# A selective-scan kernel on one Trainium2 core: one pass of the softplus moved from ScalarE to VectorE

## The chip, the core and the metric

One Trainium2 chip, one of its cores. A core has TensorE (matrix products and transposes into PSUM), VectorE, ScalarE, GpSimd and SyncE (which here issues the DMAs of the scan). In the rows of a profile they are PE (and PEld for its weight loads), DVE, ACT, POOL and SP. Each takes its own instructions in order, and they wait for each other on semaphores. The metric is the time of one execution on the device, in microseconds.

## What is computed

The program is a stack of four layers over a 4x96x64x64 input. The first two layers are convolution blocks that hold a selective state-space scan (SS2D), the other two are attention and feed-forward layers. The change touches only the scan, so this is the part of the reference to look at:

```python
delta = jax.nn.softplus(jnp.einsum('bkrl,kdr->bkdl', dt, dtproj_w) + dtproj_b[None, :, :, None])
A = -jnp.exp(A_logs)

def step(h, t):
    u_t, d_t, b_t, c_t = t
    h = jnp.exp(d_t[..., None] * A) * h + (d_t * u_t)[..., None] * b_t[:, :, None, :]
    return (h, jnp.einsum('bkdn,bkn->bkd', h, c_t))
```

There are 4 images, 4 directions, 192 channels, 16 states, and a sequence of L = 4096 positions in the first layer and 1024 in the second.

## The kernel before

`scan_phase` runs once for each of the two layers. The work is cut into chunks of 1024 positions of one image and one direction: 64 chunks in the first scan (NCH = 4 to a sequence) and 16 in the second (NCH = 1). Directions come in pairs, a forward (d = 0) and a reverse (d = 1) one (`chunks`). A chunk has STEPS = 24 steps: 8 pairs of states by 3 groups of 64 channels, so that one step is a scan of 128 partitions (2 states x 64 channels) over 1024 positions.

Each engine has a function `unit` with a hand-written loop over the 24 steps, and what is not a part of the step itself is put behind a step by tables at the top (SOFT_AT, LOW_AT, DU_AT, DUT_AT, DELTA_AT, X_AT, Y_AT). The chunk that is prepared in this way is one or two ahead.

- TensorE waits at step i for scan i (`scan_done`), then fills `ps_b` for step i + 2 by eight transposes (`fill_b`, L348); `ps_b` has two halves, so the fill of step i + 2 goes where scan i has read. Then it adds up the outputs of step i - 5 (`add_y`, L356) and does what stands behind that step: turning B (`turn_b`, L385), turning delta*u (`turn_du`, L394 and L395, at steps 1, 3, 6 and 8), the sums that make delta (`step_sum`, L379 to L381, at 11, 13 and 16), the product that goes into the softplus (`step_product`, L368 and L370, at 18, 20 and 22), and in a reverse chunk the forward result (`add_yfwd`, L364, at 21).
- ScalarE waits at step i for scan i, makes exp(delta*A) for step i + 4 (`exp_step`, L485), drains what TensorE has put into `ps_x` and `ps_y` (L491, L492, L514, L518, L524, L538), makes three or four outer products (`outer_part`, L531), and runs the passes of the softplus.
- VectorE waits for the fill of its step, for nine of the 24 steps multiplies `ps_b` in place (L632), and scans (`tensor_tensor_scan`, L640) from `dA` and `ps_b` into `h`, a ring of six.
- GpSimd copies the carries of two scans (L676), multiplies each scan by C into `hc` (L682), and behind step 6 and step 18 runs `make_low` (L655) and `make_du` (L660).
- SyncE issues all loads and stores of a chunk in `turn`, with waits on the progress of the other engines.

The softplus is log(1 + exp(-|x|)) + max(x, 0), with a correction that gives back what 1 + exp(-|x|) loses by rounding. `soft_in` puts max(x, 0) into `rl` and |x| into `low` from `ps_x`. `soft_step` then has four passes of 128x1536 on ScalarE, behind steps 0, 3, 6 and 8: `ex` = exp(-low) (L501), `lnx` = ex + 1 (L504), `low` = lnx - 1 (L507), `lnx` = Ln(lnx) in place (L509). GpSimd's `make_low` waits for the third and makes low = ex - low. TensorE's `step_sum` adds lnx, low and rl at step 11 and later. The first two chunks are prepared ahead of the loops, with the same helpers in a row.

Of the kernel before, what the change touches and what calls it, by code (L numbers as in the profile page):

```python
# [33 lines left out]
X_AT = (18, 20, 22)  # L34
YFWD_AT = 21
Y_AT = (2, 3, 5)
SOFT_AT = (0, 3, 6, 8)
LOW_AT, DU_AT = 6, 18
AUX = 11

F32 = mybir.dt.float32
# [3 lines left out]
ALU = mybir.AluOpType  # L45
ACT = mybir.ActivationFunctionType
# [3 lines left out]
def scan_phase(nc, tag, L, dram):  # L50
# [9 lines left out]
    with ExitStack() as ctx:  # L60
        def sb(name, shape, dt=F32):
            return ctx.enter_context(nc.sbuf_tensor(f"{tag}_{name}", shape, dt))

        def sem(name):
            return nc.alloc_semaphore(f"{tag}_{name}")
# [13 lines left out]
        lnx = sb("lnx", [P, PACK])  # L79
        low = sb("low", [P, PACK])  # L80
# [38 lines left out]
        y_evacuated = sem("y_evacuated")  # L119
        soft_act = sem("soft_act")  # L120
        ln1_done = sem("ln1_done")
        prep_step = sem("prep_step")
        mark = sem("mark")

# [8 lines left out]
        def slot(pair):  # L133

            return (0, 2, 0, 1, 3, 1, 3, 2)[pair]

        def chunks(eng, run):

            with eng.Fori(0, 2 * B) as R:
                for d in range(2):  # L140
                    if BC:
                        with eng.Fori(0, NCH // 2) as c2:
                            for u in range(2):
                                run(R * 8 + d * 4 + c2 * 2 + u, R * 4, d, u, c2 * 2 + u)
                    else:
                        run(R * 2 + d, R, d, d, None)

        with nc.Block() as block:
# [191 lines left out]
            def _(pe):  # L340
# [32 lines left out]
                def step_sum(W, k):  # L373

                    part = slice(k * MM, (k + 1) * MM)
                    if k == 0:
                        pe.wait_ge(soft_act, W * 4 + 4)
                        wait_alone(pe, prep_step, W * 2 + 1, mark)
                    pe.matmul(ps_x[:, :], ident[:, :], lnx[:, part], start=True, stop=False)  # L379
                    pe.matmul(ps_x[:, :], ident[:, :], low[:, part], start=False, stop=False)  # L380
                    pe.matmul(ps_x[:, :], ident[:, :], rl[:, part], start=False, stop=True).then_inc(aux_filled, 1)  # L381
# [92 lines left out]
            def _(act):  # L474
# [17 lines left out]
                    act.activation(low[:, part], ps_x[:, :], ACT.Abs, bias=dtb[:, k // 2:k // 2 + 1]).then_inc(aux_drained, 1)  # L492

                def soft_step(k, at, W, freed=None):
                    done = W * 4
                    if k == 0:
                        act.wait_ge(aux_drained, at + 3)
                        if freed is not None:
                            act.wait_ge(prep_step, freed[0])
                            act.wait_ge(delta_stored, freed[1])  # L500
                        act.activation(ex[:, :], low[:, :], ACT.Exp, scale=-1.0).then_inc(soft_act, 1)  # L501
                    elif k == 1:
                        act.wait_ge(soft_act, done + 1)
                        act.activation(lnx[:, :], ex[:, :], ACT.Identity, bias=1.0).then_inc(soft_act, 1)  # L504
                    elif k == 2:
                        act.wait_ge(soft_act, done + 2)
                        act.activation(low[:, :], lnx[:, :], ACT.Identity, bias=-1.0).then_inc(soft_act, 1)  # L507
                    else:
                        act.activation(lnx[:, :], lnx[:, :], ACT.Ln).then_inc(soft_act, 1)  # L509

                def drain_delta(at, k):
# [33 lines left out]
                act.wait_ge(ln1_done, 2)  # L545
                for k in range(3):
                    soft_in(0, k)
                for k in range(4):
                    soft_step(k, 0, 0)
                for k in range(3):  # L550
                    drain_delta(3, k)
# [9 lines left out]
                for W in (1, 2):  # L561
                    act.wait_ge(prep_step, 2 * W - 1)
                    act.wait_ge(dt_loaded, 96 * (W + 1))
                    for k in range(3):
                        soft_in(5 + 6 * W, k)
                    if W == 1:
                        for k in range(4):
                            soft_step(k, 11, 1, (2, 48))
                        for k in range(3):
                            drain_delta(14, k)  # L570

                def unit(U, V, d, parity, c):
                    at = U * AUX + AUX0
                    for i in range(STEPS):
# [25 lines left out]
                        while n0 < n1:  # L600
# [7 lines left out]
                            n0 = n0 + k1 - k0  # L608
                        if i in SOFT_AT:
                            soft_step(SOFT_AT.index(i), U * AUX + (AUX0 - 3), U + 2, (U * 2 + PREP0, U * 48 + 96))  # L610

# [5 lines left out]
            @block.vector  # L617
            def _(dve):
                dve.memset(hc[:, :, :], 0.0).then_inc(cleared, 1)
                dve.memset(one[:, :], 1.0).then_inc(cleared, 1)  # L620

                def unit(U, V, d, parity, c):
                    step = slice(None, None, -1) if d else slice(None)
                    for i in range(STEPS):
                        s = U * STEPS + i
                        pair, g = place(i)
                        dve.wait_ge(b_filled, s + 1)
                        if pair >= SP_PAIRS:
                            m = MUL_PAIRS * parity + pair - SP_PAIRS
                            if g == 0:  # L630
                                dve.wait_ge(brep_loaded[m % 2], U * (16 * MUL_PAIRS) + (32 * (m // 2 + 1) - 16 * MUL_PAIRS * parity))
                            dve.tensor_tensor(ps_b[:, i % 2, :], ps_b[:, i % 2, :], brep[m % 2][:, :], ALU.mult).then_inc(mul_done, 1)  # L632
                            dve.wait_ge(mul_done, U * (MUL_PAIRS * DG) + ((pair - SP_PAIRS) * DG + g + 1))
                        dve.wait_ge(exp_done, s + 1)
                        dve.wait_ge(prod_done, s + 1)
                        if c is None:
                            start = 0.0
                        else:
                            start = carry[:, ds(c * STEPS + i, 1)]
                        dve.tensor_tensor_scan(h[:, i % HRING, step], dA[:, i % ARING, step], ps_b[:, i % 2, step], start,  # L640
                                               ALU.mult, ALU.add).then_inc(scan_done, 1)

                dve.wait_ge(cleared, 3)
                chunks(dve, unit)

            @block.gpsimd
            def _(pool):
                pool.memset(ysb[:, :, :], 0.0)
                pool.memset(carry[:, :], 0.0).then_inc(cleared, 1)
                pool.sem_inc(prod_done, HRING)  # L650

                def make_low(W):

                    pool.wait_ge(soft_act, W * 4 + 3)
                    pool.tensor_tensor(low[:, :], ex[:, :], low[:, :], ALU.subtract).then_inc(prep_step, 1)  # L655

                def make_du(W, drained):
                    pool.wait_ge(aux_drained, drained)
                    pool.wait_ge(xc_loaded, W * 48 + 48)
                    pool.tensor_tensor(xu[:, :], ex[:, :], xu[:, :], ALU.mult).then_inc(prep_step, 1)  # L660

                make_low(0)
                make_du(0, 6)
                make_low(1)
                make_du(1, 17)

                def unit(U, V, d, parity, c):
                    for i in range(STEPS):
                        s = U * STEPS + i
                        pair, g = place(i)  # L670
                        if i % 2 == 0:
                            pool.wait_ge(scan_done, s + 2)
                            if c is not None:
                                end = 0 if d else CH - 1
                                k = i % HRING
                                pool.tensor_copy(carry[:, ds(c * STEPS + (STEPS + i), 2)],  # L676
                                                 h[:, k:k + 2, end:end + 1].rearrange("p a n -> p (a n)"))
                        if g == 0:
                            use = 1 if pair in (2, 3, 4, 7) else 0
                            pool.wait_ge(crep_loaded[slot(pair)], U * 64 + (use * 32 + 32))  # L680
                        pool.wait_ge(ysum_done, s + (1 + YLAG + DG - CRING))
                        pool.tensor_tensor(hc[:, i % CRING, :], h[:, i % HRING, :], crep[slot(pair)][:, :], ALU.mult).then_inc(prod_done, 1)  # L682
                        if i == LOW_AT:
                            make_low(U + 2)
                        if i == DU_AT:
                            make_du(U + 2, U * AUX + (AUX0 + 8))

                chunks(pool, unit)
# [19 lines left out]
def wait_alone(eng, sem, value, mark):  # L708

    eng.wait_ge(sem, value)  # L710
    eng.sem_inc(mark, 1)
# [1632 lines left out]
```

## Time and profile before

| what | us |
|---|---|
| median of 3 runs | 9277.35 |
| lowest and highest | 9275.42 and 9287.61 |
| the profiled execution | 9289.41 |
| its span | 9287.9 |
| the first scan, back to back, from and to | 1058 to 5500 |
| the second scan, back to back, from and to | 6697 to 7800 |

Busy over the whole span: TensorE 8112.6 us (87%), VectorE 7674.7 (83%), ScalarE 6519.7 (70%), GpSimd 5482.7 (59%). The rest of the span is the front and back phases of the two layers and the token layers behind them. In a row of the profile, times are us unless marked ns, L640 is line 640 of the kernel, "out<-in" names the tiles, and what stands in brackets or behind the bar is how long the engine had been idle before the instruction, and what ended that.

### The profile page before, as it was taken

The numbers are of one execution on the slowest core, as the hardware profiler recorded it, in microseconds if no ns is written. First come the engines' busy times: TensorE is split into PE (matmuls) and PEld (weight loads), VectorE is DVE, ScalarE is ACT, GpSimd is POOL, SyncE is SP. The second block draws the span as 40 slices with busy tenths as digits, with TensorE's granted clock in tenths as the row PEclk, the third lists the DMA queues.
The fourth block names the chain that finished last, engine by engine and source line by source line (L and its number), as shares of the span: only waits on it lengthen the run. The fifth ranks groups of instructions, "written<-read, shape, count | busy, mean of one in ns | idle before, by whom it ended". The sixth has DMA issues, their size and how long they took to land. (4 is left out here: it accounts for less than half of the span.)

```text
span 9287.9 us, 125207 instructions
## 1 busy us (share of the span) xinstructions
PE 8112.6 (87%) x33788; PEld 3688.5 (40%) x33788; DVE 7674.7 (83%) x6133; ACT 6519.7 (70%) x11656; POOL 5482.7 (59%) x3094
## 2 busy tenths in 40 slices
PE   8997699999999999999999977788699997877777
PEld 2332344444444444444444432233244443222222
DVE  7887599999999999999999978767399997986545
ACT  2221699999999999999999975111499997012444
POOL 1322599999999999999999960000398995000000
PEclk9999899999999999999999989899799998887777
DMA  1232456655655656656565679110355655110000
GB/s 49 79 80 76 103 145 149 148 147 144 150 149 140 155 144 147 152 144 151 147 149 144 149 169 232 37 46 18 84 144 143 150 148 142 32 48 18 14 16 19
DMA packets 377954, 1046.04 MB, mean 113 GB/s; under 512 B 90652, under 2 KB 93884, under 8 KB 372746
## 3 DMA queue, kind: packets, MB, share of 16 engines
q1 hardware_dynamic: 367884, 977.54, 42.5%
q0 software_dynamic: 8672, 58.64, 2.4%
q10 hardware_dynamic: 896, 4.72, 0.2%
q14 instruction: 378, 3.10, 0.1%
q8 instruction: 124, 2.03, 0.1%
HBM read 815.13 MB, written 225.53 MB: 112 GB/s over the span
## 5 line engine op out<-in xcount | busy, mean ns | idle before, releaser
L682 POOL TENSOR_TENSOR scan_hc<-scan_h,scan_crep 128x1024 f32<-128x1024 f32 x1920 | 4515.3, 2374 | 107.4 <-DVE scan_h L640 93.1
L640 DVE TENSOR_TENSOR_SCAN scan_h<-scan_dA,scan_carry,scan_ps_b 128x1024 f32<-128x1024 f32 x1536 | 3517.8, 2334 | 247.9 <-PE scan_ps_b L348 110.1
L531 ACT ACTIVATE scan_outer<-scan_duT,scan_bT 128x192 f32<-128x192 f32 x6452 | 2459.5, 465 | 0.1
L485 ACT ACTIVATE scan_dA<-scan_drep,scan_rates 128x1024 f32<-128x1024 f32 x1928 | 2236.0, 1160 | 56.3 <-DVE scan_h L640 44.6
L356 PE MATMUL scan_ps_y<-scan_hc,scan_sel 128*64 128x512 f32 x7720 | 2103.0, 624 | 0.0
L348 PEld LDWEIGHTS scan_ps_b<-scan_ident,scan_outer 128*128 128x128 f32 x9632 | 1055.9, 142 | 837.8 <-issue 430.8
L348 PE MATMUL scan_ps_b<-scan_ident,scan_outer 128*128 128x128 f32 x9632 | 1323.6, 281 | 65.1 <-DVE scan_h L640 42.6
L632 DVE TENSOR_TENSOR scan_ps_b<-scan_ps_b,scan_brep 128x1024 f32<-128x1024 f32 x720 | 875.1, 1215 | 203.8 <-PE scan_ps_b L348 202.5
L640 DVE TENSOR_TENSOR_SCAN scan_h<-scan_dA,scan_ps_b 128x1024 f32<-128x1024 f32 x384 | 858.0, 2274 | 101.9 <-PE scan_ps_b L348 96.5
L973 POOL COPY front_xct<-front_xcn 96x512 f32 (+1 forms) x80 | 228.0, 2921 | 1134.5 <-ACT front_xcn L1105 1134.5
L348 PEld LDWEIGHTS scan_ps_b<-scan_ident,scan_duT 128*128 128x128 f32 x5760 | 638.8, 142 | 479.2 <-DVE scan_h L640 255.5
L348 PE MATMUL scan_ps_b<-scan_ident,scan_duT 128*128 128x128 f32 x5760 | 789.0, 281 | 42.1 <-DVE scan_h L640 36.9
L1201 DVE SCALAR_TENSOR_TENSOR front_conv<-front_hp,front_dw,front_conv 96x512 f32<-96x512 f32 x992 | 662.1, 738 | 0.0
L1038 PE MATMUL front_ps<-front_hp,front_w 96*96 (+1 forms) x1440 | 634.2, 597 | 8.2 <-DVE front_hp L1149 8.2
L356 PEld LDWEIGHTS scan_ps_y<-scan_hc,scan_sel 128*64 128x64 f32 x7720 | 384.6, 135 | 328.6 <-issue 313.7
L1019 PE MATMUL front_ps<-front_xp,front_diag 96*96 96x512 f32 x864 | 414.0, 640 | 45.3 <-DVE front_xp L1160 45.3
L1105 ACT ACTIVATE front_xcn<-front_ps,front_cb 96x512 f32<-96x512 f32 x80 | 54.6, 683 | 546.2 <-PE front_ps L1038 546.2
L1173 DVE SCALAR_TENSOR_TENSOR front_band<-front_xp,front_dec,front_band 96x1024 f32<-96x1024 f32 (+1 forms) x420 | 428.3, 1097 | 4.3 <-ACT front_hp L1092 4.3
L1533 DVE SCALAR_TENSOR_TENSOR back_rout<-back_pad,back_rec,back_rout 96x1024 f32<-96x1024 f32 (+1 forms) x420 | 428.0, 1097 | 0.0
L655 POOL TENSOR_TENSOR scan_low<-scan_ex,scan_low 128x1536 f32<-128x1536 f32 x84 | 290.4, 3457 | 205.0 <-ACT scan_low L507 205.0
L1423 PE MATMUL back_ps<-back_pad,back_diag 96*96 96x512 f32 x864 | 384.2, 608 | 18.2 <-ACT back_pad L1466 18.2
L1038 PEld LDWEIGHTS front_ps<-front_hp,front_w 96*96 96x96 f32 x1440 | 233.1, 162 | 403.5 <-issue 403.5
(224 smaller groups left out, 8323.9 us busy)
## 6 DMA issues: line engine op xcount, KB each, us to landing
scan_crep<-scratch_c SPq DMA_DIRECT2D x1296, 256.0 KB, 4.3
scan_drep<-scratch_delta SPq DMA_DIRECT2D x492, 256.0 KB, 7.8
scan_brep<-scratch_b SPq DMA_DIRECT2D x488, 256.0 KB, 5.2
scratch_y<-scan_ysb SPq DMA_DIRECT2D x164, 384.0 KB, 4.4
scan_xu<-scratch_xc SPq DMA_DIRECT2D x84, 512.0 KB, 8.9
scratch_delta<-scan_ex SPq DMA_DIRECT2D x84, 512.0 KB, 5.6
scan_ysb<-scratch_y SPq DMA_DIRECT2D x80, 384.0 KB, 10.7
scan_xu<-scratch_xc SPq DMA_DIRECT2D x168, 128.0 KB, 9.2
```

The costliest lines, as they stand in the source:

```text
L348: last = pe.transpose(ps_b[:, i % 2, blk * P:(blk + 1) * P], src.rearrange("p n d -> p (n d)"), ident[:, :])
L356: last = pe.matmul(ps_y[k * QD:(k + 1) * QD, g, :], sel[:, :], hc[:, i % CRING, k * MM:(k + 1) * MM], start=(pair == 0), stop=(i in LAST), ...
L485: act.activation(dA[:, i % ARING, :], drep[parity][g][:, :], ACT.Exp, scale=rates[parity][:, col:col + 1]).then_inc(exp_done, 1)
L531: last = act.activation(outer[(parity + p) % 2][:, blk, :, n, :], duT[parity][:, blk, :, 0, :], ACT.Copy, scale=bT[parity][:, blk, col:col ...
L632: dve.tensor_tensor(ps_b[:, i % 2, :], ps_b[:, i % 2, :], brep[m % 2][:, :], ALU.mult).then_inc(mul_done, 1)
L640: dve.tensor_tensor_scan(h[:, i % HRING, step], dA[:, i % ARING, step], ps_b[:, i % 2, step], start, ALU.mult, ALU.add).then_inc(scan_done, 1)
L682: pool.tensor_tensor(hc[:, i % CRING, :], h[:, i % HRING, :], crep[slot(pair)][:, :], ALU.mult).then_inc(prod_done, 1)
L1019: last = pe.matmul(ps[0:C, bank, :], diag[:, s, t, :], taps(xpv, t // 6, t % 6, 16 * k, 16), start=(t == 0), stop=(t == 35))
L1038: last = pe.matmul(ps[0:C, h, :], w3[:, t, h * C:(h + 1) * C], hpv[:, ds(j * RJ + (HALO - 1 + t // 3), RJ), HALO - 1 + t % 3:HALO - 1 + t ...
L1173: dve.scalar_tensor_tensor(out=out, in0=src, scalar=dec[:, s, t:t + 1], in1=out, op0=ALU.mult, op1=ALU.add).then_inc(band_step, 1)
L1201: dve.scalar_tensor_tensor(out=out, in0=src, scalar=wt, in1=out, op0=ALU.mult, op1=ALU.add).then_inc(conv_step, 1)
L1533: dve.scalar_tensor_tensor(out=out, in0=src, scalar=rec[:, s, t:t + 1], in1=out, op0=ALU.mult, op1=ALU.add).then_inc(rec_step, 1)
```

## The change

VectorE gets `take_one`, which makes low = lnx - 1 with a `tensor_scalar`, once for each chunk behind its sixth scan (ONE_AT = 5 counts from 0) and twice ahead of the loops. ScalarE's third pass is gone, and its Ln goes from behind step 8 to behind step 7 and waits for the new semaphore `one_off`, as `make_low` on GpSimd does. The counts of `soft_act` go from four to three for a chunk.

```diff
-SOFT_AT = (0, 3, 6, 8)
-LOW_AT, DU_AT = 6, 18
+SOFT_AT = (0, 3, 7)
+ONE_AT, LOW_AT, DU_AT = 5, 6, 18
...
+        one_off = sem("one_off")
...
-                        pe.wait_ge(soft_act, W * 4 + 4)
+                        pe.wait_ge(soft_act, W * 3 + 3)
...
-                    done = W * 4
+                    done = W * 3
...
-                    elif k == 2:
-                        act.wait_ge(soft_act, done + 2)
-                        act.activation(low[:, :], lnx[:, :], ACT.Identity, bias=-1.0).then_inc(soft_act, 1)
                     else:
+                        act.wait_ge(one_off, W + 1)
                         act.activation(lnx[:, :], lnx[:, :], ACT.Ln).then_inc(soft_act, 1)
...
-                for k in range(4):
+                for k in range(3):
                     soft_step(k, 0, 0)
...
+                def take_one(W):
+
+                    wait_alone(dve, soft_act, W * 3 + 2, mark)
+                    dve.tensor_scalar(low[:, :], lnx[:, :], 1.0, None, ALU.subtract).then_inc(one_off, 1)
+
...
                         dve.tensor_tensor_scan(h[:, i % HRING, step], dA[:, i % ARING, step], ps_b[:, i % 2, step], start,
                                                ALU.mult, ALU.add).then_inc(scan_done, 1)
+                        if i == ONE_AT:
+                            take_one(U + 2)
 
                 dve.wait_ge(cleared, 3)
+                take_one(0)
+                take_one(1)
                 chunks(dve, unit)
...
-                    pool.wait_ge(soft_act, W * 4 + 3)
+                    pool.wait_ge(one_off, W + 1)
                     pool.tensor_tensor(low[:, :], ex[:, :], low[:, :], ALU.subtract).then_inc(prep_step, 1)
```

`wait_alone` is a wait followed by a sem_inc on `mark`, a semaphore for which nobody waits.

## Rows read from the trace of the kernel before

**Rows 1.** Both scans: stretch, length, busy (x) of PE PEld DVE ACT POOL, clock, DMA
```profile
1058.00:5500.00 4442.00, 4222.05 (x21608) 2109.96 (x21606) 4170.25 (x2105) 4335.41 (x7972) 4113.92 (x2423) 0.99 0.60 148
6697.00:7800.00 1103.00, 1054.95 (x5329) 527.25 (x5326) 1010.28 (x521) 1072.56 (x1970) 991.15 (x409) 0.98 0.60 147
```

**Rows 2.** Groups by line, 2000 to 5000 us: count, busy us, mean ns, idle before
```profile
L640 DVE TENSOR_TENSOR_SCAN scan_h<-scan_dA,scan_carry,scan_ps_b 128x1024 f32<-128x1024 f32 x1033 | 2366.2, 2334 | 133.7 <-PE scan_ps_b L348 77.9
```

**Rows 3.** Timeline of VectorE in a forward chunk: start, us, instruction, [idle before]
```profile
3351.17 1.23 DVE L632 TENSOR_TENSOR scan_ps_b<-scan_ps_b,scan_brep 128x1024 f32<-128x1024 f32 x1 [0.68 <-PE scan_ps_b L348]
3352.54 6.82 DVE L640 TENSOR_TENSOR_SCAN scan_h<-scan_dA,scan_carry,scan_ps_b 128x1024 f32<-128x1024 f32 x3
3359.28 1.21 DVE L632 TENSOR_TENSOR scan_ps_b<-scan_ps_b,scan_brep 128x1024 f32<-128x1024 f32 x1
3360.63 4.58 DVE L640 TENSOR_TENSOR_SCAN scan_h<-scan_dA,scan_carry,scan_ps_b 128x1024 f32<-128x1024 f32 x2
...
3366.48 6.82 DVE L640 TENSOR_TENSOR_SCAN scan_h<-scan_dA,scan_carry,scan_ps_b 128x1024 f32<-128x1024 f32 x3
...
3396.09 6.82 DVE L640 TENSOR_TENSOR_SCAN scan_h<-scan_dA,scan_carry,scan_ps_b 128x1024 f32<-128x1024 f32 x3
```

**Rows 4.** Timeline of TensorE in the same chunk
```profile
3349.11 0.33 PE L394 MATMUL scan_ps_x<-scan_ident,scan_xu 128*128 128x128 f32 x1 [1.31 <-ACT scan_bT L518]
...
3368.53 0.33 PE L394 MATMUL scan_ps_x<-scan_ident,scan_xu 128*128 128x128 f32 x1 [1.09 <-ACT scan_duT L524]
...
3373.52 1.09 PE L348 MATMUL scan_ps_b<-scan_ident,scan_outer 128*128 128x128 f32 x8
...
3375.56 1.12 PE L379 MATMUL scan_ps_x<-scan_lnx,scan_ident 128*128 128x512 f32 x2
```

**Rows 5.** Timeline of ScalarE in the same chunk
```profile
3356.12 1.50 ACT L504 ACTIVATE scan_lnx<-scan_ex 128x1536 f32<-128x1536 f32 x1
...
3365.25 1.50 ACT L507 ACTIVATE scan_low<-scan_lnx 128x1536 f32<-128x1536 f32 x1
3366.62 1.16 ACT L485 ACTIVATE scan_dA<-scan_drep,scan_rates 128x1024 f32<-128x1024 f32 x1
...
3398.48 1.15 ACT L485 ACTIVATE scan_dA<-scan_drep,scan_rates 128x1024 f32<-128x1024 f32 x1 [0.49 <-DVE scan_h L640]
```

**Rows 6.** Timeline of GpSimd in the same chunk
```profile
3357.43 4.69 POOL L682 TENSOR_TENSOR scan_hc<-scan_h,scan_crep 128x1024 f32<-128x1024 f32 x2
3363.14 0.19 POOL L676 COPY scan_carry<-scan_h 128x2 f32 x1 [1.02 <-DVE scan_h L640]
...
3366.82 3.45 POOL L655 TENSOR_TENSOR scan_low<-scan_ex,scan_low 128x1536 f32<-128x1536 f32 x1 [1.17 <-ACT scan_low L507]
```

**Rows 7.** First front phase: VectorE beside GpSimd's copies; last, durations ns min/median/max by line
```profile
72.55 1.28 DVE L1206 TENSOR_SCALAR front_conv<-front_hp,front_dw,front_cbias 96x512 f32 x1
...
71.33 2.23 POOL L973 COPY front_xct<-front_xcn 96x512 f32 x1 [19.98 <-ACT front_xcn L1105]
...
73.41 1.35 POOL L973 COPY front_xct<-front_xcn 96x512 f32 x1
...
L1206 DVE TENSOR_SCALAR front_conv<-front_hp,front_dw,front_cbias x64: 529/540/1473, 50.7 to 859.2; 96x512 f32 x64
...
L973 POOL COPY front_xct<-front_xcn x80: 1047/1354/8318, 71.3 to 6548.2; 96x512 f32 x64, 96x512 f32<-96x512 f32 x16
```

**Rows 8.** Groups by line and form, VectorE's TENSOR_SCALAR of two sizes
```profile
L1170 DVE TENSOR_SCALAR front_band<-front_xp,front_dec 96x1024 f32<-96x1024 f32 x8 | 5.7, 746 | 0.5
...
L1170 DVE TENSOR_SCALAR front_band<-front_xp,front_dec 96x512 f32<-96x512 f32 x4 | 1.9, 476 | 0.0
```

**Rows 9.** Timeline of the second scan, around the end of a scan 5
```profile
6766.62 1.53 ACT L504 ACTIVATE scan_lnx<-scan_ex 128x1536 f32<-128x1536 f32 x1
...
6767.79 2.38 POOL L682 TENSOR_TENSOR scan_hc<-scan_h,scan_crep 128x1024 f32<-128x1024 f32 x1 [0.61 <-DVE scan_h L640]
```

**Rows 10.** Timeline ahead of the first loop
```profile
1045.77 1.23 DVE L632 TENSOR_TENSOR scan_ps_b<-scan_ps_b,scan_brep 128x1024 f32<-128x1024 f32 x1 [38.74 <-PE scan_ps_b L348]
```

More of the change, by code:

```diff
@@ L566, in _ @@
                     if W == 1:
-                        for k in range(4):
+                        for k in range(3):
                             soft_step(k, 11, 1, (2, 48))
```

## The prediction, written before the result was known

> **What bounds the kernel now.** The reader should first see that no single engine explains it. In the two stretches where scans run back to back, 5545 us in all, ScalarE is busy 5408 us (97.5%), TensorE 5277 us, VectorE 5181 us and GpSimd 5105 us [rows 1]. ScalarE looks like the bound, and the pass that the change takes off it (L507) is one of its longer instructions. In 3000 us of the first scan 1033 scans ran [rows 2]; with 24 to a chunk a chunk lasts 69.7 us, and there are 80 chunks (64 and 16). ScalarE idles 1.7 us of that, VectorE 4.6 us (6.6%).
>
> Then I read one forward chunk instruction by instruction, to see which chain closes the loop. VectorE waits 0.68 us for a fill of ps_b, multiplies, starts scans 4, 5 and 6 at 3352.54, and works with no idle time (no row up to there has one) through the scan that is the last of the three begun at 3366.48, scan 11, which ends at 3373.30 [rows 3]. TensorE's fill that needs scan 11 starts at 3373.52 [rows 4]. From there TensorE and VectorE hand ps_b to each other up to scan 19, the first of the three begun at 3396.09, ending about 3398.44 [rows 3]. ScalarE had been waiting for it: 0.49 us of idle before 3398.48 [rows 5]. From there ScalarE has work without a gap until it has drained the turned B rows early in the next chunk, and TensorE waits 1.31 us for that drain [rows 4], then fills ps_b, and VectorE's scan 4 follows. So the loop runs **through ScalarE only from step 19 to step 2, and through VectorE and TensorE from scan 4 to scan 19**. L507 stands at step 6, outside ScalarE's part; the new VectorE instruction stands behind scan 5, inside VectorE's.
>
> **The change, part by part.** *L507 off ScalarE, 80 times, and Ln moved up from step 8 to step 7.* It starts at 3365.25 and the next instruction at 3366.62, so 1.37 us a chunk [rows 5]. What this frees is TensorE's 1.09 us wait at 3368.53 for the duT drain of step 7 [rows 4]. But the next fills wait for scans 9 to 11, and the one for scan 11 starts only 0.22 us after that scan's end (3373.52 against 3373.30). So the gain is at most 0.2 us a chunk: VectorE is late next.
>
> *GpSimd's low pass* (L655) idled 1.17 us for L507 [rows 6]; it now finds low ready. GpSimd is not on the chain here, gain nothing. Its reader, TensorE's delta sums of step 11 at 3375.56, comes 5.3 us behind the end of this pass at 3370.27 [rows 4, 6] and shifts with the scans itself, so it stays covered.
>
> *The wait on VectorE.* take_one needs lnx (L504), which ends at 3357.62 [rows 5]. Scan 5 ends at 3357.13: scans 4 to 6 start at 3352.54 and end at 3359.36, and scan 6 takes 2.32 from 3357.05 [rows 3]. So VectorE waits 0.5 us, plus a semaphore, for which the nearest row is GpSimd's start at 3366.82 behind L507's end at 3366.75: 0.07 us [rows 5, 6]. It is ready at about 3357.7. In 74 of the 80 chunks lnx ends 0.25 to 0.75 us behind scan 5; in the other six it is up to 0.4 us ahead. Behind the waiting instruction are queued all further scans, and behind those GpSimd's products, TensorE's fills and ScalarE's exponentials.
>
> *The instruction itself*, 128x1536 f32, SBUF to SBUF. The nearest rows are a TENSOR_SCALAR of 96x1024 at 746 ns and 96x512 at 476 ns [rows 8]: 0.27 us for 512 elements, so 0.746 + 0.270 = 1.0 us. If it ran at one element where these run at two, the slope doubles and it takes about 1.8 us; that is the upper bound. I take 1.0.
>
> *What it meets on GpSimd.* GpSimd starts the product of scan 4 at 3357.43 and runs two back to back, 4.69 us, so the first ends at about 3359.8 [rows 6]. It is under way when take_one gets ready at 3357.7. Is that harmless? The first front phase has such a pair: VectorE's TENSOR_SCALAR takes 0.53 to 0.54 us alone but 1.28 at 72.55, where a GpSimd COPY that began at 71.33 runs until 73.56; it ends at 73.83, 0.28 us behind the COPY. The next COPY, from 73.41, took 1.35 us where the shortest takes 1.05 [rows 7]. The same 0.28 us returns in some forty such pairs of that phase. Present scans show nothing of this kind, 2.32 us each beside GpSimd at work all the time. So an SBUF-to-SBUF pass of VectorE without a second tensor waits for GpSimd's instruction to end, and gets in before the following one. Whether GpSimd's TENSOR_TENSOR holds VectorE up as its COPY does no row shows; I assume so. The two bounds are no hold-up (ready plus 1.0 us) and both products ahead of it (until 3362.1).
>
> With the hold-up, take_one ends 0.28 us behind the product for its first 512 columns and 0.54 later for the other 1024: 3359.8 + 0.8 = 3360.6. Scan 6 started at 3357.05 and would now start at about 3360.55: **3.5 us late**. Less the 0.2 of slack: 3.3 us a chunk. In the second scan the product begins at 6767.79, 0.2 us sooner relative to the scan, and lnx ends at 6768.15 [rows 9]: 3.1 us. GpSimd's second product is pushed back by up to 1 us; it idles 1.02 us before its next copy already [rows 6] and then waits for the later scan 7, so this is covered.
>
> The Trainium skill states such an exclusion as a rule (SBUF — State Buffer, section "SBUF: two separate sides"): a VectorE instruction that uses both read ports and a GpSimd instruction lock each other out for the whole instruction, whichever starts first. The COPY rows agree. Taken to the letter take_one would begin at the product's end, not 0.25 us before it, and the sum would be 20 us higher.
>
> *Before the loops.* take_one(0) and (1) stand where VectorE has nothing until 1045.77 but the first scans, which have 40 us to spare, and no GpSimd work [rows 10]; ScalarE's pass of 1.5 becomes one of 1.0 on VectorE: 4 times 0.5, 2 us gained. SP gets no instruction more or less; its waits shift with the chunk. The sem_inc on mark is not costed: it belongs to no chain.
>
> **Sum.** 60 x 3.3 + 14 x 3.1 + 6 x 0.8 (chunks in which take_one starts before the product) - 2 = 244 us. The profiled execution took 9289.4 us (span 9287.9), so its like would take 9533; the median of the three runs is 12 lower, so the forecast is **9522 us**.
>
> **Rivals.**
> *No hold-up.* GpSimd's TENSOR_TENSOR may leave VectorE alone. Then scan 6 is late by the wait 0.6 and 1.0 us, less 0.2: 1.4 x 80 = 112, less 2: 9387. For it: the hold-up is shown for COPY only. Against: forty pairs and none without it.
> *Both products first.* GpSimd starts its second product before VectorE gets in: 2.3 us more, 5.6 x 80 = 450: 9725. Against: in rows 7 VectorE comes between two COPYs.
> *Faster: ScalarE is the bound after all.* At 97.5% busy, every chunk shortens by the 1.37 us of L507, 110 us: 9167. It needs VectorE to take the new work in its idle 4.6 us a chunk. It decides at scan 11: the fill behind it must find TensorE still busy, which holds only for a delay of scan 6 under 0.2 us. Against: take_one alone is five times that, and none of the idle time lies between scans 4 and 11.
> *Nothing to measure.* Delay and gain cancel, about 9277, if a chunk has a slack of 1.4 us that I don't see, in the reverse chunks with their added work on TensorE, say.
> *Slow mode.* take_one at 1.8 us, with the hold-up: 80 x 0.8 more, 9586. It is part of the forecast's own range.
>
> **How the numbers follow.** Hold-up, forecast 0.72 (slow mode in it 0.1); no hold-up 0.12; both products 0.06; faster 0.05; nothing 0.05. The range takes in no hold-up and slow mode, 9380 to 9610; left out are both products, faster and nothing, 0.16. The chances, with 0.2% (19 us) as what a measurement can tell: slower 0.90, same 0.05, faster 0.05.
>
> **What the profile after would show.** Right: no L507; VectorE TENSOR_SCALAR on low, 80 of them with a recorded time well over 1.0 us, near 2.9, ending some 0.8 us behind a GpSimd product; those before the loops at 1.0; chunks of 73 us; ScalarE busy near 91% and idle before L485 for scans. Wrong: a take_one of 1.0 us in the chunks (no hold-up), or a chunk no longer than 69.7 us, which would say that scans 4 to 11 are not on the loop.

## The result, and the profile after

The kernel after the change takes 9579.7 us (median of 4 runs, 9575.2 to 9593.5); beside them the kernel before took 9276.4 us (4 runs, 9271.7 to 9287.6). The ratio is 1.0324 [1.0310, 1.0339]: slower by 303 us, where 245 were forecast. The profiled execution took 9578.2 us (span 9576.3 against 9287.9), so 288 us of the difference can be followed in the two traces.

The forecast terms, by scan, against what the starts and ends of the scans give:

| part | forecast, us | measured, us | how measured |
|---|---|---|---|
| up to the end of the first scan | 60 x 3.3 + 4 x 0.8 - 1 = +200 | +271 | last scan ends at 5768.9, before 5498.3 |
| from there to the end of the second scan | 14 x 3.1 + 2 x 0.8 - 1 = +44 | +25 | 8095.4 - 5768.9, before 7799.4 - 5498.3 |
| behind it | 0 | -8 | spans less these ends |

From the start of one chunk to that of the next the first scan takes 73.85 us on average where it took 69.67, and the second 72.16 where it took 70.05 (the first chunk of each, which carries the start, left out).

First, the new instruction. This is VectorE's timeline of a forward chunk of the kernel after, the one that answers to [rows 3]; columns as there.

```profile
3489.43 1.23 DVE L636 TENSOR_TENSOR scan_ps_b<-scan_ps_b,scan_brep 128x1024 f32<-128x1024 f32 x1 [0.66 <-PE scan_ps_b L349]
3490.81 4.58 DVE L644 TENSOR_TENSOR_SCAN scan_h<-scan_dA,scan_carry,scan_ps_b 128x1024 f32<-128x1024 f32 x2
3496.06 2.82 DVE L624 TENSOR_SCALAR scan_low<-scan_lnx 128x1536 f32<-128x1536 f32 x1 [0.66 <-ACT scan_lnx L505]
3498.80 2.33 DVE L644 TENSOR_TENSOR_SCAN scan_h<-scan_dA,scan_carry,scan_ps_b 128x1024 f32<-128x1024 f32 x1
```

The three scans that stood in one row of 6.82 us [rows 3] are now two and one, with L624 between them. Scan 5 ends at 3495.39, VectorE waits 0.66 us for lnx, the instruction is recorded with 2.82 us, and scan 6 starts at 3498.80. It used to start 0.08 us ahead of scan 5's end and now starts 3.41 behind it: 3.49 us late. GpSimd's timeline of the same stretch:

```profile
3495.70 5.38 POOL L690 TENSOR_TENSOR scan_hc<-scan_h,scan_crep 128x1024 f32<-128x1024 f32 x2
3504.91 0.18 POOL L684 COPY scan_carry<-scan_h 128x2 f32 x1 [3.83 <-DVE scan_h L644]
```

Its two products took 4.69 us [rows 6] and now take 5.38. The first still takes 2.4, so it ends at about 3498.1, and take_one at 3498.88, 0.8 us behind it; the second is 0.7 us longer, the time in which take_one has its turn. VectorE's and GpSimd's waits lie *inside* the recorded durations, so no view of idle time shows them. take_one is held up like this in 73 of the 80 chunks, where 74 were forecast. All 84 of these instructions by line (least, median and largest duration in ns), with the idle time ahead of them (us, times):

```profile
L624 DVE TENSOR_SCALAR scan_low<-scan_lnx x84: 934/2823/3104, 964.7 to 8042.4; 128x1536 f32<-128x1536 f32 x84
...
  ACT scan_lnx L505: 194.7, 78
```

The smallest is the instruction's own length, and the ones ahead of the loops, where GpSimd is idle, have it too:

```profile
1020.32 0.96 DVE L624 TENSOR_SCALAR scan_low<-scan_lnx 128x1536 f32<-128x1536 f32 x1 [54.61 <-ACT scan_lnx L505]
1021.19 4.58 DVE L644 TENSOR_TENSOR_SCAN scan_h<-scan_dA,scan_carry,scan_ps_b 128x1024 f32<-128x1024 f32 x2
```

This second row also says that the first scan of all waits for lnx and take_one: it starts at 1021.2 instead of 1002.4. Most of that comes back, since the fill it then waits for was late anyhow [rows 10]; the second chunk starts 6 us later than before.

What the forecast lacked is on TensorE. Two chunks of the kernel after, both forward, this time by windows (from, to, length, busy time and count of PE, PEld, DVE, ACT, POOL, granted clock, DMA share, GB/s):

```profile
3478.27:3550.36 72.09, 66.09 (x338) 33.16 (x336) 68.23 (x35) 67.31 (x125) 65.13 (x39) 0.98 0.56 138
3622.43:3696.72 74.29, 68.55 (x338) 34.31 (x336) 68.39 (x35) 67.64 (x125) 65.20 (x39) 0.93 0.55 133
```

The first is the 68.8 us of a forward chunk before (the median of 31) plus 3.3. The second does the same work with a mean granted clock of 0.93 instead of 0.98 and takes 2.2 us more. TensorE's timeline in the first:

```profile
3495.45 1.09 PE L349 MATMUL scan_ps_b<-scan_ident,scan_duT 128*128 128x128 f32 x8
3496.47 1.08 PE L357 MATMUL scan_ps_y<-scan_hc,scan_sel 128*64 128x512 f32 x4
3501.19 1.97 PE L349 MATMUL scan_ps_b<-scan_ident,scan_outer 128*128 128x128 f32 x8 [3.64 <-DVE scan_h L644]
3503.09 1.79 PE L357 MATMUL scan_ps_y<-scan_hc,scan_sel 128*64 128x512 f32 x4
...
3505.74 1.09 PE L349 MATMUL scan_ps_b<-scan_ident,scan_duT 128*128 128x128 f32 x8
```

and in the second, at the same place of the chunk:

```profile
3645.37 1.97 PE L349 MATMUL scan_ps_b<-scan_ident,scan_outer 128*128 128x128 f32 x8 [3.64 <-DVE scan_h L644]
3647.26 1.98 PE L357 MATMUL scan_ps_y<-scan_hc,scan_sel 128*64 128x512 f32 x4
...
3650.58 1.97 PE L349 MATMUL scan_ps_b<-scan_ident,scan_duT 128*128 128x128 f32 x8
3652.48 1.98 PE L357 MATMUL scan_ps_y<-scan_hc,scan_sel 128*64 128x512 f32 x4
3654.39 1.25 PE L349 MATMUL scan_ps_b<-scan_ident,scan_outer 128*128 128x128 f32 x8
```

TensorE cannot make the fill of step 8 until scan 6 has read the half of ps_b that it goes to; it idles 3.64 us. At the end of this idle time the granted clock is 0.5 (the 1.2 GHz level instead of 2.4), and a fill of 1.09 us takes 1.97. In the first chunk the clock falls at 3501.15 and stays low for 3.4 us, and the chain absorbs it. In the second it falls at 3644.51, still in the idle time, and stays low for 10.2 us, 9.4 of them with TensorE at work again; VectorE waits 1.51 us for a fill:

```profile
3640.23 2.83 DVE L624 TENSOR_SCALAR scan_low<-scan_lnx 128x1536 f32<-128x1536 f32 x1 [0.66 <-ACT scan_lnx L505]
...
3652.67 1.23 DVE L636 TENSOR_TENSOR scan_ps_b<-scan_ps_b,scan_brep 128x1024 f32<-128x1024 f32 x1 [1.51 <-PE scan_ps_b L349]
```

Counted in the granted clock of the trace between 1100 and 5400 us, the kernel before has 14 falls to the low level, 48 us long together, and the kernel after 59, 406 us long. What TensorE did just before them: in the kernel before, a wait of 1.1 to 1.4 us for ScalarE's drains of bT or duT, the two in [rows 4]; in the kernel after, the new idle time in 53 of the 59 and the wait for bT in six. In the first scan of the kernel after, every chunk has some low clock. Forward chunks with 3.4 us of it last 71.9 us on average (20 chunks), forward chunks with 6.8 us or more last 74.3 (11). Of the reverse chunks 28 of 31 have the longer kind, and last 75.2.

The two scans as a whole, to set beside [rows 1]:

```profile
1058.00:5769.00 4711.00, 4379.43 (x21613) 2184.21 (x21613) 4355.66 (x2170) 4306.03 (x7912) 4157.93 (x2423) 0.95 0.57 139
6975.00:8094.00 1119.00, 1052.34 (x5264) 525.46 (x5264) 1029.52 (x529) 1041.16 (x1924) 986.62 (x405) 0.97 0.59 144
```

ScalarE is busy 91.4% of the first (97.6% before): it was relieved, and the chunk got longer.

### The profile page after: what moved, and what is told of

It is laid out like the page before. It is cut to its first block and busy times, and to the rows that moved or that the text cites. A ratio compares the mean times of both kernels' runs of the same rounds, so it can differ in the third digit from the quotient of the medians.

```text
span 9576.3 us, 125371 instructions
## 1 busy us (share of the span) xinstructions
PE 8267.8 (86%) x33788; PEld 3765.1 (39%) x33788; DVE 7897.2 (82%) x6217; ACT 6469.5 (68%) x11572; POOL 5540.0 (58%) x3094
## 3 DMA queue, kind: packets, MB, share of 16 engines
q8 instruction: 124, 2.03, 0.1%
## 5 line engine op out<-in xcount | busy, mean ns | idle before, releaser
L690 POOL TENSOR_TENSOR scan_hc<-scan_h,scan_crep 128x1024 f32<-128x1024 f32 x1920 | 4564.5, 2399 | 156.6 <-DVE scan_h L644 128.8
L530 ACT ACTIVATE scan_outer<-scan_duT,scan_bT 128x192 f32<-128x192 f32 x6452 | 2435.1, 450 | 8.3 <-PE scan_ps_b L349 8.2
L486 ACT ACTIVATE scan_dA<-scan_drep,scan_rates 128x1024 f32<-128x1024 f32 x1928 | 2211.0, 1147 | 252.3 <-DVE scan_h L644 243.0
L357 PE MATMUL scan_ps_y<-scan_hc,scan_sel 128*64 128x512 f32 x7720 | 2183.2, 646 | 0.0
L349 PE MATMUL scan_ps_b<-scan_ident,scan_outer 128*128 128x128 f32 x9632 | 1364.8, 287 | 312.9 <-DVE scan_h L644 295.6
L349 PEld LDWEIGHTS scan_ps_b<-scan_ident,scan_outer 128*128 128x128 f32 x9632 | 1089.0, 146 | 1111.5 <-issue 548.0
L349 PEld LDWEIGHTS scan_ps_b<-scan_ident,scan_duT 128*128 128x128 f32 x5760 | 667.1, 147 | 443.1 <-DVE scan_h L644 216.0
L349 PE MATMUL scan_ps_b<-scan_ident,scan_duT 128*128 128x128 f32 x5760 | 823.7, 289 | 12.7 <-DVE scan_h L644 3.8
L684 POOL COPY scan_carry<-scan_h 128x2 f32 x768 | 146.7, 191 | 549.3 <-DVE scan_h L644 547.9
```

Of the source, the lines that this page charges most:

```text
L349: last = pe.transpose(ps_b[:, i % 2, blk * P:(blk + 1) * P], src.rearrange("p n d -> p (n d)"), ident[:, :])
L357: last = pe.matmul(ps_y[k * QD:(k + 1) * QD, g, :], sel[:, :], hc[:, i % CRING, k * MM:(k + 1) * MM], start=(pair == 0), stop=(i in LAST), ...
L486: act.activation(dA[:, i % ARING, :], drep[parity][g][:, :], ACT.Exp, scale=rates[parity][:, col:col + 1]).then_inc(exp_done, 1)
L530: last = act.activation(outer[(parity + p) % 2][:, blk, :, n, :], duT[parity][:, blk, :, 0, :], ACT.Copy, scale=bT[parity][:, blk, col:col ...
```

## The experiments

"After" and "before" name the kernel that each is an edit of. Ratios are against the kernel before, run on the same chip. The last two columns are mean chunk periods in the traces (before 69.67 and 70.05, after 73.85 and 72.16).

| run | edit | median, us | ratio | first scan | second scan |
|---|---|---|---|---|---|
| e1 | after, the pass on no engine | 9235.4 | 0.9958 [0.9944, 0.9972] | 69.52 | 68.38 |
| e2 | after, pass behind scan 7 | 9325.2 | 1.0049 [1.0032, 1.0066] | 70.37 | 69.47 |
| e3 | after, two columns only | 9470.1 | 1.0210 [1.0193, 1.0227] | 72.44 | 71.60 |
| e4 | before, Exp behind step 1 | 9330.9 | 1.0060 [1.0043, 1.0077] | 70.32 | 70.24 |
| e5 | after, the fill of step 5 done thrice | 9516.2 | 1.0253 [1.0236, 1.0270] | 72.84 | 71.76 |
| e6 | after, the pass reads PSUM | 9407.3 | 1.0135 [1.0119, 1.0152] | 71.52 | 70.92 |
| e7 | before, Exp behind step 2 | 9339.8 | 1.0067 [1.0050, 1.0084] | 70.42 | 70.68 |
| e8 | after, the pass on GpSimd | 9275.1 | 0.9995 [0.9985, 1.0004] | 69.61 | 68.82 |
| e9 | e1 and e7 together | 9189.3 | 0.9901 [0.9884, 0.9917] | 68.68 | 67.85 |
| e10 | e2 and e7 together | 9244.3 | 0.9965 [0.9951, 0.9979] | 69.53 | 68.22 |
| e11 | e8 and e7 together | 9226.5 | 0.9943 [0.9927, 0.9960] | 69.13 | 67.94 |

**Is ScalarE's pass worth anything, by itself?** e1 takes it off ScalarE and puts it nowhere.

```diff
-                        if i == ONE_AT:
-                            take_one(U + 2)
...
-                    pool.wait_ge(one_off, W + 1)
-                    pool.tensor_tensor(low[:, :], ex[:, :], low[:, :], ALU.subtract).then_inc(prep_step, 1)
+                    pool.wait_ge(soft_act, W * 3 + 2)
+                    pool.tensor_tensor(low[:, :], ex[:, :], ex[:, :], ALU.subtract).then_inc(prep_step, 1)
```

> Neither engine takes one off: L507 is gone from ScalarE and VectorE gets nothing. GpSimd's pass subtracts ex from ex in its place, so the rounding correction of the softplus is left out; the length of every other instruction stays. My theory, that the loop of a chunk passes through VectorE and TensorE from scan 4 to scan 19 and ScalarE's step 6 is outside it: at most 0.2 us a chunk faster, 9255 to 9277 us. Rival, that ScalarE at 97.5% busy is the bound: 80 x 1.37 = 110 us faster, 9167.

Measured: 9235.4. That is 20 us below the range. In the first scan a chunk loses 0.15 us of the 1.37 that the pass took, as forecast; in the second it loses 1.7, which was not. So all that the change adds to this, from 9235 to 9580, is the price of VectorE's instruction: 344 us, 4.3 a chunk.

**Is it the place beside GpSimd's product?** e2 has the same instruction two scans later, where GpSimd waits for VectorE.

```diff
-ONE_AT, LOW_AT, DU_AT = 5, 6, 18
+ONE_AT, LOW_AT, DU_AT = 7, 6, 18
```

> The changed kernel with VectorE's pass behind scan 7 in place of scan 5. lnx is long ready there and GpSimd is idle, waiting for scan 7 itself, so VectorE's instruction starts first. Hold-up theory: it takes 0.96 us in every chunk, scan 8 is late by about 1.0, less 0.2 of slack 0.8 us a chunk: 9277 + 64 = 9340 us, perhaps up to 50 more if TensorE's clock keeps falling as in the changed kernel. Rival, that what costs is a further instruction and wait in VectorE's stream, wherever it stands: as the changed kernel, 9560 to 9580.

Measured: 9325.2, 15 us below the estimate and far from the rival. The new instruction in this kernel, all 84 by line:

```profile
L624 DVE TENSOR_SCALAR scan_low<-scan_lnx x84: 932/934/961, 966.8 to 7788.1; 128x1536 f32<-128x1536 f32 x84
```

Not one takes more than 0.96 us. VectorE's timeline shows it, and GpSimd's shows who pays instead:

```profile
3388.56 0.94 DVE L624 TENSOR_SCALAR scan_low<-scan_lnx 128x1536 f32<-128x1536 f32 x1
3389.41 2.34 DVE L644 TENSOR_TENSOR_SCAN scan_h<-scan_dA,scan_carry,scan_ps_b 128x1024 f32<-128x1024 f32 x1
```

```profile
3388.81 0.73 POOL L684 COPY scan_carry<-scan_h 128x2 f32 x1 [1.02 <-DVE scan_h L644]
```

The copy of two columns, 0.18 us elsewhere, arrives 0.25 us after take_one has begun and takes 0.73: it ends when take_one is done. This meeting is in 62 of the 80 chunks. The exclusion works both ways, and this way VectorE, through which the loop runs, is not held up.

**Is the hold-up a wait, whatever the size?** e3 leaves the pass 2 of its 1536 columns.

```diff
-                    dve.tensor_scalar(low[:, :], lnx[:, :], 1.0, None, ALU.subtract).then_inc(one_off, 1)
+                    dve.tensor_scalar(low[:, 0:2], lnx[:, 0:2], 1.0, None, ALU.subtract).then_inc(one_off, 1)
```

> The changed kernel with VectorE's pass cut to 2 of 1536 columns (and GpSimd's pass as ex minus ex, so that the correction of the softplus is left out). Hold-up theory: the short instruction still waits for GpSimd's product to end, its record is about 2 us long, scan 6 starts about 2.6 us behind the end of scan 5 in place of 3.41, a chunk gets about 2.5 us longer: 9277 + 200 = 9477, to 9530 with the lower clock. Rival, that length and semaphore wait are what costs: 0.7 us less 0.2, 9277 + 40 = 9317.

```profile
L624 DVE TENSOR_SCALAR scan_low<-scan_lnx x84: 144/2034/2397, 961.8 to 7939.1; 128x2 f32<-128x2 f32 x84
```

Measured: 9470.1. Two columns take 0.14 us alone and 2.03 beside a product. Of the 344 us, 235 are there with hardly any work done.

**Does it matter that the source is in SBUF?** e6 reads 1024 columns of ps_b from PSUM instead of 1536 of lnx from SBUF. It stands at the same place, just ahead of scan 6.

```diff
+                        if i == ONE_AT + 1:
+                            wait_alone(dve, soft_act, (U + 2) * 3 + 2, mark)
+                            dve.tensor_scalar(junk[:, :], ps_b[:, i % 2, :], 1.0, None, ALU.subtract).then_inc(one_off, 1)
```

> The changed kernel with VectorE's pass replaced by one that reads PSUM: 1024 columns of ps_b into a tile of its own, behind the same wait for lnx and ahead of scan 6 (low is made of ex minus ex, so the correction of the softplus is left out). Hold-up theory, with the second read port as its place: this instruction does not wait for GpSimd, its record is about 1.2 us like the products of VectorE on ps_b, scan 6 starts about 1.8 us behind the end of scan 5, 1.5 us a chunk: 9370 to 9400 us. Rival, that anything that VectorE does at this point waits for GpSimd's product (by writing to SBUF, or by the semaphores): a record near 2.9 us and 9560.

```profile
L643 DVE TENSOR_SCALAR scan_junk<-scan_ps_b x80: 1211/1225/1226, 1051.6 to 7865.8; 128x1024 f32<-128x1024 f32 x80
```

Measured: 9407.3, and 1211 to 1226 ns in all 80 chunks, beside the same GpSimd products, which keep their length of 2.4 us. With its source in PSUM the pass is not held up once. It is slower by itself (1024 columns in 1.22 us against 1536 in 0.94) and still beats the change by 172 us. The Trainium skill (SBUF — State Buffer, section "SBUF: two separate sides") names as VectorE's side of the lock an operation in a two-port mode or with two SBUF inputs; by that rule a pass with no input in SBUF goes free, and the trace agrees, with 1.21 to 1.23 us in every chunk.

**What is TensorE's slow clock worth?** e5 keeps the change and has TensorE write the same data three times in the last fill ahead of the idle time.

```diff
-                    for blk in range(NBLK):
+                    for blk in list(range(NBLK)) * times:
...
-                            fill_b(s + 2, m, parity, U * SP_PAIRS + 1)
+                            fill_b(s + 2, m, parity, U * SP_PAIRS + 1, 3 if i == 5 else 1)
```

> The changed kernel with TensorE's fill behind scan 5 (of step 7) written three times over, the same values each time: 2 us more work in a stretch in which it stands idle for VectorE, and nothing else. Theory, that what the sum missed is TensorE's granted clock, which falls in nearly every chunk behind this idle stretch (59 falls, 406 us of low clock between 1100 and 5400 us against 14 and 48 us before): with the stretch filled the falls go, forward chunks last 72.1 us throughout and reverse ones 73.3, 9500 to 9530 us. Rival, that the longer chunks come of a ring or of GpSimd's second product: 9580 as the changed kernel, or more for the added work.

TensorE's timeline in it:

```profile
3611.32 2.84 PE L349 MATMUL scan_ps_b<-scan_ident,scan_duT 128*128 128x128 f32 x24
3614.09 1.08 PE L357 MATMUL scan_ps_y<-scan_hc,scan_sel 128*64 128x512 f32 x4
3617.09 1.09 PE L349 MATMUL scan_ps_b<-scan_ident,scan_outer 128*128 128x128 f32 x8 [1.91 <-DVE scan_h L644]
```

The idle time is 1.91 us here, as in 43 of the 80 chunks (within 0.1 us), instead of 3.64, and the fill behind it takes 1.09, not 1.97. Measured: 9516.2. The falls drop from 59 to 36, their length from 406 to 147 us, and 64 us come back by *more* work on TensorE. The expectation that the falls go altogether missed: 20 of those left come at or soon after the end of the 1.9 us that are still idle, 16 after the wait for bT. The mean chunk of the first scan is now 3.17 us above that of before. The 24 of its chunks in which the clock never falls last 72.12 us (forward) and 73.48 (reverse), against 68.97 and 70.03 for such chunks of the kernel before: 3.15 and 3.45 more.

**Which chains run through ScalarE?** e4 and e7 move the first softplus pass (Exp) away from the drain of the turned B rows, for which TensorE waits 1.31 us early in the chunk [rows 4].

```diff
-SOFT_AT = (0, 3, 6, 8)
+SOFT_AT = (1, 3, 6, 8)
```

> The kernel before with one number changed: ScalarE's first softplus pass (L501) behind step 1 in place of step 0, so that the drain of the turned B rows comes 1.37 us sooner. No work is taken off any engine. Theory of the loop (ScalarE only from step 19 to that drain): TensorE's wait of 1.31 us for the drain goes, and VectorE's wait of 0.68 us before scan 4: 0.5 to 0.8 us a chunk, 9215 to 9240 us. Rival, that ScalarE's total is the bound: nothing changes, 9277. A third: the pass then delays the next drain (duT of step 2) and the wait only moves: 9277 to 9300.

e7 has `(2, 3, 6, 8)` there.

> The kernel before with ScalarE's first softplus pass (L501) behind step 2, that is behind both early drains. No work is taken off. Theory of the loop, mended by the last run (ScalarE has its part from step 19 up to the first duT drain at step 2): both drains come 1.37 us sooner, VectorE's wait of 0.68 us before scan 4 goes, 9215 to 9240 us. Rival, that the outer products or TensorE's own work are next at once: 9270 to 9290.

Both came out slower, 9330.9 and 9339.8, and both theories of a gain missed. Three views of TensorE's waits, each over 2000 to 5000 us (us in total, times, longest), show what became of the gain. The kernel before:

```profile
PE scan_ps_x L394 <- ACT scan_bT L518: 49.8, 43, 1.4
PE scan_ps_b L348 <- DVE scan_h L640: 47.5, 114, 0.7
PE scan_ps_x L394 <- ACT scan_duT L524: 40.3, 43, 1.1
```

e7, with the Exp out of the way of bT:

```profile
PE scan_ps_x L394 <- ACT scan_duT L524: 69.7, 42, 1.7
PE scan_ps_b L348 <- DVE scan_h L640: 58.7, 114, 0.7
PE scan_ps_b L348 <- ACT scan_outer L531: 12.9, 31, 0.7
```

e1, with the pass taken off ahead of duT:

```profile
PE scan_ps_b L349 <- DVE scan_h L644: 68.4, 150, 0.7
PE scan_ps_x L395 <- ACT scan_bT L517: 51.0, 43, 1.6
```

Before, TensorE waits for ScalarE twice in a chunk: for bT (49.8 us in 43 chunks) and, at step 7, for duT (40.3). e7 removes the first and the second grows to 69.7. e1 removes the second, the first stays at 51.0, and the waits for scans grow from 47.5 to 68.4. The forecast's loop had only the first in it.

That explains why nothing is won, but not why e7 loses 0.7%. The granted clock does. e7 has 32 falls, 113 us, where the kernel before has 14 and 48, and each of the 32 comes at most 2.2 us behind a duT wait that has grown to between 1.5 and 1.7 us, as in this row:

```profile
3400.07 0.33 PE L394 MATMUL scan_ps_x<-scan_ident,scan_xu 128*128 128x128 f32 x1 [1.70 <-ACT scan_duT L524]
```

Chunks of the first scan, sorted by whether the clock is at the low level in some part of them (mean us, number of chunks in brackets):

| run | forward, never low | reverse, never low | forward, low in part | reverse, low in part |
|---|---|---|---|---|
| before | 68.97 (23) | 70.03 (25) | 69.52 (8) | 71.09 (6) |
| e1 | 68.85 (19) | 69.87 (29) | 69.58 (12) | 70.47 (2) |
| e7 | 68.77 (18) | 69.98 (11) | 70.88 (13) | 71.85 (20) |
| e9, below | 67.99 (31) | 69.36 (31) | none | none |

In the chunks that keep their clock e7 is 0.05 to 0.2 us faster than before, though the longer wait for duT is in nearly all of them (42 waits in 3000 us). The whole loss is in the chunks with low clock, 33 where there were 14, and 20 of them are reverse ones. e4 has the same 32 falls.

**Both waits at once.** e9 is e1 with the Exp of e7.

```diff
-SOFT_AT = (0, 3, 7)
+SOFT_AT = (2, 3, 7)
```

> Two edits at once that did little or nothing alone: nobody takes one off (as the first run, correction of the softplus left out) and ScalarE's first pass behind step 2 (as e7). Theory of two paths that run side by side from scan 19 to TensorE's step 8, one through ScalarE with L507 and one through VectorE's scans, 0.2 us apart: both are now shortened, the forward chunks of the first scan get about 0.8 us shorter than 68.7, the whole 9180 to 9210 us. Rival, that the first scan is bound elsewhere (TensorE from step 8 on, reverse chunks by their added products): 9220 to 9240, as the first run.

TensorE's waits in it, the same stretch:

```profile
PE scan_ps_b L349 <- DVE scan_h L644: 63.9, 132, 0.7
PE scan_ps_b L349 <- ACT scan_outer L530: 13.7, 32, 0.8
PE scan_ps_x L395 <- ACT scan_duT L523: 12.7, 44, 0.3
```

Measured: 9189.3. One part alone gives -0.4%, the other alone +0.7%; together they give -1.0%. Two things are in this. In the chunks that keep their clock each part alone gives 0.05 to 0.2 us, and both together 0.98 (forward) and 0.67 (reverse): that is what two chains side by side look like. And the wait for duT is down to 12.7 us in 44 chunks, the one for bT is gone, and with them every fall of the clock: there is none between 1100 and 5400 us.

**Where the pass can go.** e8 does it on GpSimd, in `make_low`, with all of the computation kept.

```diff
+                    wait_alone(pool, soft_act, W * 3 + 2, mark)
+                    pool.tensor_scalar(low[:, :], lnx[:, :], 1.0, None, ALU.subtract).then_inc(one_off, 1)
                     pool.wait_ge(one_off, W + 1)
```

> The pass that takes one off done by GpSimd itself just ahead of its low pass, a TENSOR_SCALAR on the engine that before waited 1.2 us for it and idles 5 us a chunk; VectorE gets nothing. Its length no trace shows; COPY of 512 columns at 1.05 us says 2.5 to 3.2 us for 1536. Theory: no hold-up, since VectorE issues nothing that meets it, and ScalarE is relieved as in the run without the pass: 9235 to 9280 us. Rival, that GpSimd now is the bound: 3 us more a chunk on an engine with 5.3 us to spare, products late for TensorE's sums and the ring of six, 9300 to 9450.

Measured: 9275.1, no change. GpSimd's group for it (count, busy us, mean ns, idle before):

```profile
L659 POOL TENSOR_SCALAR scan_low<-scan_lnx 128x1536 f32<-128x1536 f32 x84 | 343.5, 4089 | 112.5 <-ACT scan_lnx L505 112.5
```

4.09 us a chunk on an engine that already did 4114 of 4442 us [rows 1]; it ends 40 us above e1, which has the pass nowhere. e10 and e11 add the Exp of e7 to e2 and to e8:

> VectorE takes one off behind scan 7 (as e2, before GpSimd's copy starts, so that nothing holds it up) and ScalarE's first pass stands behind step 2. Two-path theory: 1.0 us more on VectorE's path, 0.8 us of it given back ahead of scan 4, ScalarE's path 1.4 shorter: 9250 to 9290 us, against 9325 with the one edit and 9580 for the changed kernel. Rival: e7's slower reverse chunks stay and nothing is given back, 9340 to 9380.

> GpSimd takes one off (4.1 us, as e8) and ScalarE's first pass stands behind step 2. Two-path theory: 9200 to 9240 us, the best version with all of the computation. Rival: GpSimd, busy over 97% of the time, gives it back: 9275 or more.

Measured: 9244.3, 6 us below its range, and 9226.5. Neither has a fall of the clock between 1100 and 5400 us. Of all kernels here that do the whole computation e11 is the fastest: 0.57% below the kernel before, 3.7% below the kernel after.

## Why the prediction came out as it did

**The hold-up: the step held, in mechanism and size.** GpSimd's TENSOR_TENSOR holds the pass up as its COPY did in [rows 7]. Forecast: ready 0.57 us behind scan 5, recorded for near 2.9 us, ending 0.8 behind the product, scan 6 late by 3.5. Measured: 0.66, 2.82, 0.8, 3.49. e2 (another place, same instruction, no hold-up), e3 (same place, no work, still held) and e6 (same place, PSUM source, free) rule out that it was the pass's own length. The rule of the Trainium skill that the prediction cited (SBUF — State Buffer, section "SBUF: two separate sides"), taken to the letter, would make take_one end 0.96 us behind the product; the trace has 0.8.

**The length of the pass alone: held.** 0.96 us against the 1.0 forecast. The upper bound of 1.8 is refuted.

**The rivals: fell.** No hold-up (9387) by L624's 2.82 us. Both products first (9725) because take_one comes between the two. ScalarE as the bound (9167) by e1: without the pass anywhere the kernel takes 9235, not 9167, and that with 1.7 us a chunk in the second scan only. Nothing (9277) by the result.

**The term of 60 x 3.3 was mis-sized: +200 became +271.** 3.3 is right for a chunk in which TensorE keeps its clock: in e5 such chunks are 3.15 (forward) and 3.45 us (reverse) longer than before. But TensorE's clock was put at nothing, without a reason. "All further scans, and behind those GpSimd's products, TensorE's fills" were named as late, but not that TensorE would idle 3.64 us for them and come back at the low clock. No row could size an idle time of that length, as [rows 4] have none above 1.31 us; but the trace of the kernel before does show 14 falls, 48 us, behind waits of 1.1 to 1.4 us, so the direction could have been read. In e5, with about half of that idle time filled, the first scan ends 208 us later than before in place of 271, and the whole kernel takes 9516. That this is so near the forecast's 9522 is partly luck: the second scan gives +20 in e5, not +44, and 147 us of low clock are still in it.

**The 14 x 3.1 of the second scan was mis-sized the other way: +44 became +25.** The step that failed is "the gain is at most 0.2 us a chunk". It was read from one forward chunk of the first scan and used for both. e1 shows 0.15 us there but 1.7 in the second scan: with the pass off ScalarE a part of the hold-up is paid back. A part of the 1.7 is the clock: before, it falls in 11 of the 14 chunks counted, in e1 in two. In the few chunks without a fall e1 is still 1.0 to 1.5 us faster (67.49 against 68.99 forward, 69.00 against 69.99 reverse). Why ScalarE weighs more in the second scan stays open.

**"Through ScalarE only from step 19 to step 2" was incomplete.** A second chain, by duT of step 7 and so through L507, runs beside it, near enough that removing one wait leaves or lengthens the other (e1, e7) and both must go (e9). For the forecast of the first scan this cost little, since the hold-up exceeds either.

**Of the -2 us ahead of the loops the half in the first scan was +6**: take_one(1) stands ahead of scan 0 on VectorE and waits there for lnx, as the row at 1020.32 shows. The 40 us to spare took up most of the 18.8, not all. In the second scan scan 0 is 10 us late too, but the second chunk starts 7 us sooner after the end of the first scan than before; that is in the +25, and its cause stays open, like that of the -8 us behind the second scan.

## What to carry to other kernels

Price a pass that is moved to VectorE at the point where it lands, not by its length: this one is 0.96 us long, made the next scan 3.5 us late beside a GpSimd product, and cost 1.1 us a chunk (e2 less e1, 90 us in 80) two scans later, where GpSimd waits for VectorE anyway. The hold-up lies inside the recorded duration, so compare the median with the minimum of a group, not the idle time. When a wait is removed and nothing is won, look for the one that takes its place and remove both. When a change makes TensorE idle longer in one piece, read the granted clock behind that gap, and compare chunks with and without low clock before a chain is blamed.

## What the hardware did that I had not expected

- TensorE's granted clock fell to half at the end of an idle time of 3.64 us, in a stretch where TensorE is busy 93% of the time (4379 of 4711 us); it stayed low for 3.4 us in one chunk and 10.2 in another. Giving TensorE 16 useless matmuls more a chunk made the kernel 64 us faster.
- It fell after much shorter waits too: behind 1.1 to 1.4 us in the kernel before (14 times), behind 1.5 to 1.7 us in e7 (32 times). In e9, where both waits for ScalarE are all but gone, it did not fall once between 1100 and 5400 us.
- An instruction for 2 columns on VectorE took 2.03 us beside GpSimd's product and 0.14 without.
- On GpSimd a TENSOR_SCALAR with one input of 128x1536 takes 4.09 us, longer than the TENSOR_TENSOR of the same size with two, 3.45 [rows 6].
- The hold-up runs the other way too: GpSimd's copy of two columns takes 0.73 us instead of 0.18 when VectorE's pass began before it.
